# An eight-layer decoder kernel: norms inside the blocks of their stages, a rewritten convolution and wide attention, and another order of ScalarE's work in the head-mixing stage

### What is the reference?

```python
    x = x + _L0_xattn_ref(_layernorm(x, axis=-1), ctx_512, ...)
    x = x + _L0_ffn_ref(_layernorm(x, axis=-1), ...)      # f0: heads mixed within one position, 8 experts
    x = x + _L1_xattn_ref(_layernorm(x, axis=-1), ...)    # a1: 16 heads of 64
    x = x + _L1_ffn_ref(_layernorm(x, axis=-1), ...)      # f1: below
    x = x + _L2_xattn_ref(_layernorm(x, axis=-1), ...)    # a2: one head of 128
    x = x + _L2_ffn_ref(_layernorm(x, axis=-1), ...)      # f2: routed experts
    x = x + _L3_xattn_ref(_layernorm(x, axis=-1), ...)    # a3: 16 heads of 8
    x = x + _L3_ffn_ref(_layernorm(x, axis=-1), ...)      # f3: routed and shared experts

    def _L1_ffn_ref(x, w1, conv_w, conv_b, w2):           # act_quant: rows to 8 bits; weight_quant: -1, 0, 1
        h = bit_linear(x, w1)
        h = depthwise_conv1d(h.transpose(0, 2, 1), conv_w, conv_b)
        h = h.transpose(0, 2, 1)
        h = jax.nn.silu(h)
        return bit_linear(h, w2)

    def _L2_xattn_ref(query, key, value, Wq, bq, Wk, bk, Wv, bv):
        ...
        scores = jnp.einsum('bqe,bke->bqk', q, k)
        attn = jax.nn.softmax(scores, axis=-1)
        out = jnp.einsum('bqk,bke->bqe', attn, v)
        return out
```

### What does the change do?

- `layer_norm` and `moments` are gone as blocks. Their instructions are the first ones of the block of a2, f2, f3 (class `LayerNorm`) and f1; ScalarE's root comes first, the table load for the next function after it.
- f1: no general flow of stages any more. The weights' mean magnitudes are summed by ScalarE (`Abs` with accumulation), the rounding of the second weight is spread over other places, multiplication by the row scales goes by four pieces, the row maxima and the second quantisation by halves.
- a2: the output product takes the unnormalised values, the row sums are brought into columns, and the division is part of the last addition. The bias product is made early.
- f0: ScalarE makes both exponentials first, then `g.wqk`, then the first tile's turned values; `g.wvo` comes after the first tile's logits' input.
- `fill_pause` puts products of ones on ones, whose results nothing reads, on TensorE in f1 and a2.

```diff
-def layer_norm(nc, g, name, ahead):
-    with ExitStack() as c:
...
+def fill_pause(nc, g, bank, n):
+    for _ in range(n):
+        nc.tensor.matmul(bank[:, 0:P], g.ones[:, :], g.ones[:, :], start=True, stop=True)
...
+class LayerNorm:
+    def __init__(self, nc, g, stack, sem, name):
+        sb = lambda n, s: stack.enter_context(nc.sbuf_tensor(f"{name}_{n}", s, F32))
+        self.nc, self.g, self.stats, self.xn = nc, g, sb("stats", [P, NT, 6]), sb("xn", [P, NT, D])
+        self.stats_done, self.moments_done, self.std_done = sem("stats_done"), sem("moments_done"), sem("std_done")
+        self.rstd_done, self.xn_done, self.turned, self.xnT_done = sem("rstd_done"), sem("xn_done"), sem("xn_turned"), sem("xnT_done")
+    def by_vector(self, dve):
+        nc, g, stats = self.nc, self.g, self.stats
+        for t in range(NT):
+            nc.vector.bn_stats(stats[:, t, :], g.x[:, t, :]).then_inc(self.stats_done, 1)
+        for t in range(NT):
+            dve.wait_ge(self.stats_done, t + 1)
+            nc.vector.bn_aggr(g.mv[:, t, :], stats[:, t, :]).then_inc(self.moments_done, 1)
+        dve.wait_ge(self.std_done, 1)
+        nc.vector.reciprocal(g.rstd[:, :], g.std[:, :]).then_inc(self.rstd_done, 1)
+        dve.wait_ge(self.rstd_done, 1)
+        for t in range(NT):
+            nc.vector.tensor_scalar(self.xn[:, t, :], g.x[:, t, :], g.mv[:, t, 0:1], g.rstd[:, t:t + 1], ALU.subtract, ALU.mult).then_inc(self.xn_done, 1)
+    def root(self, act):
+        nc, g = self.nc, self.g
+        act.wait_ge(self.moments_done, NT)
+        nc.scalar.activation(g.std[:, :], g.mv[:, :, 1], ACT.Sqrt, bias=g.cols[:, 0:1]).then_inc(self.std_done, 1)
+    def turn(self, pe, bank):
+        for t in range(NT):
+            pe.wait_ge(self.xn_done, t + 1)
+            self.nc.tensor.transpose(bank[:, t * P:(t + 1) * P], self.xn[:, t, :], self.g.ident[:, :]).then_inc(self.turned, 1)
+    def turned_out(self, act, bank):
+        act.wait_ge(self.turned, NT)
+        self.nc.scalar.activation(self.g.xnT[:, 0, :], bank[:, 0:S], ACT.Copy).then_inc(self.xnT_done, 1)
...
-        layer_norm(nc, g, name + "n", ahead)
+        norm = LayerNorm(nc, g, c, sem, name)
+        xbo, rec2 = sb("xbo", [P, S]), sb("rec2", [P, QT])
...
+        PAUSE = {"F": 4, "Q1": 4, "Q2": 3}
...
+        bo_mm, bo_added, ps_x = sem("bias_made"), sem("bias_added"), ps_m[MB - 1]
+        ps_out = ps_s[0:QT]
...
+                if k in PAUSE or k == "M":
+                    fill_pause(nc, g, ps_s[0], PAUSE.get(k, 4 if op.get("first") else 1))
...
+                        pe.wait_ge(norm.xnT_done, 1)
...
                     elif k == "N":
                         pe.wait_ge(sv, op["s"] * SV + 2 * SV)
-                        rows_ = DC * PAIR
-                        for j in range(HG):
-                            r = nc.tensor.matmul(ps_w[rows_ * j:rows_ * j + rows_, 0:S], g.ones[:, 0:rows_], sum_v[:, op["par"], j * S:(j + 1) * S],
-                                                 start=True, stop=True)
+                        for q in range(QT):
+                            r = nc.tensor.matmul(ps_w[:, q:q + 1], sum_v[:, op["par"], q * P:(q + 1) * P], g.ones[:, 0:1], start=True, stop=True)
                     elif k == "O":
-                        pe.wait_ge(od, at(op, "od"))
+                        pe.wait_ge(ac, at(op, "ac"))
                         for q in range(QT):
-                            nc.tensor.matmul(ps_w[:, q * D:(q + 1) * D], g.ones[0:1, :], bo[:, :], start=True, stop=False)
-                            for gg in range(G):
-                                r = nc.tensor.matmul(ps_w[:, q * D:(q + 1) * D], on[:, gg, q * P:(q + 1) * P], wvo[:, gg, :],
-                                                     start=False, stop=gg == G - 1)
+                            r = nc.tensor.matmul(ps_out[q][:, 0:D], acc[:, q * P:(q + 1) * P], wvo[:, 0, :], start=True, stop=True)
                     r.then_inc(mj, 1)
+                    if k == "F":
+                        norm.turn(pe, ps_o)
+                        for q in range(QT):
+                            r = nc.tensor.matmul(ps_x[:, q * D:(q + 1) * D], g.ones[0:1, :], bo[:, :], start=True, stop=True)
+                        r.then_inc(bo_mm, 1)
...
+            norm.root(act)
             nc.scalar.activation(warm[:, :], g.ones[:, 0:1], ACT.Exp)
...
+                    norm.turned_out(act, ps_o)
...
+            norm.by_vector(dve)
+            dve.wait_ge(bo_mm, 1)
+            nc.vector.tensor_tensor(xbo[:, :], ps_x[:, 0:S], g.xb[:, 0, :], ALU.add).then_inc(bo_added, 1)
...
                 elif k == "ND":
                     dve.wait_ge(mj, at(op, "mj"))
-                    nc.vector.reciprocal(rec[:, :], ps_w[:, 0:S]).then_inc(mf, 1)
-                    dve.wait_ge(mf, at(op, "mf"))
-                    dve.wait_ge(ac, at(op, "ac"))
-                    nc.vector.tensor_tensor(on[:, op["g"], :], acc[:, :], rec[:, :], ALU.mult).then_inc(od, 1)
+                    nc.vector.reciprocal(rec2[:, :], ps_w[:, 0:QT]).then_inc(mf, 1)
                 elif k == "OD":
                     dve.wait_ge(mj, at(op, "mj"))
-                    xb = g.xb[:, 0, :]
-                    nc.vector.tensor_tensor(xb, ps_w[:, 0:S], xb, ALU.add).then_inc(mf, 1)
+                    dve.wait_ge(mf, at(op, "mf", 1))
+                    for q in range(QT):
+                        r = nc.vector.scalar_tensor_tensor(g.x[:, q, :], ps_out[q][:, 0:D], rec2[:, q:q + 1], xbo[:, q * D:(q + 1) * D],
+                                                           ALU.mult, ALU.add)
+                    r.then_inc(mf, 1)
...
-def moments(nc, g, name, ahead):
-    with ExitStack() as c:
...
-            exponents(0)
-            act.wait_ge(next_fold, 1)
-            for k in range(2):
-                r = nc.scalar.activation(g.wqk[:, k * 8:(k + 1) * 8, :, :],
-                                         ps_t[k][:, :].rearrange("p (h c) -> p h c", c=DC)[:, :, None, :].broadcast_to([P, 8, 2, DC]),
-                                         ACT.Copy, scale=next_scale)
-            r.then_inc(next_folded, 1)
-            exponents(1)
-            act.wait_ge(next_fold, 2)
-            for k in range(2):
-                for j in range(2):
-                    part = slice(j * DC, (j + 1) * DC)
-                    r = nc.scalar.activation(g.wvo[part, 4 * k:4 * k + 4, j, :], ps_q[k][part, :].rearrange("p (s d) -> p s d", d=D), ACT.Copy)
-            r.then_inc(next_folded, 1)
-            root_ready(nc, g)
...
+            exponents(0)
+            exponents(1)
+            queries_out()
+            turned_out(0)
+            root_ready(nc, g)
+            root_of_squares(0)
+            act.wait_ge(z2_turned, 1)
+            nc.scalar.activation(z2T[:, 0, :], ps_u[0][:, 0:P], ACT.Copy, scale=gamma2[:, 0:1]).then_inc(z2T_done, 1)
+            values_out()
+            turned_out(1)
+            root_of_squares(1)
...
+            fill_pause(nc, g, ps_u, 8)
+            pe.wait_ge(sized_up, 2)
+            nc.tensor.matmul(ps_y[:, 0:2], g.ones[:, :], wsum[:, :], start=True, stop=True).then_inc(mean_mm, 1)
+            fill_pause(nc, g, ps_u, 10)
+            pe.wait_ge(identb_done, 1)
+            pe.wait_ge(zi_done, 1)
+            for q in range(QT):
+                r = nc.tensor.transpose(ps_t[:, q * P:(q + 1) * P], zi[:, q, :], identb[:, :])
+            r.then_inc(turned, 1)
+            pe.wait_ge(diag_done, QT)
+            for q in range(QT):
+                r = nc.tensor.matmul(ps_b[:, q * P:(q + 1) * P], g.ones[:, :], diag[:, q, :], start=True, stop=True)
+            r.then_inc(turned, 1)
+            pe.wait_ge(xiT_done, 1)
+            pe.wait_ge(tern[0], 3)
+            for f in range(FC):
+                nc.tensor.matmul(ps_h[:, f * S:(f + 1) * S], wb[0][:, f * P:(f + 1) * P], xiT[:, :], start=True, stop=True).then_inc(up, 1)
+            fill_pause(nc, g, ps_u, 16)
+            for f in range(FC):
+                pe.wait_ge(shaped, f + 1)
+                for q in range(QT):
+                    c0 = f // HF * 512 + q * HF * P + f % HF * P
+                    r = nc.tensor.transpose(ps_u[:, c0:c0 + P], hs[:, f, q * P:(q + 1) * P], g.ident[:, :])
+                r.then_inc(back, 1)
+            pe.wait_ge(invb_done, 1)
+            fill_pause(nc, g, ps_b, 12)
+            for q in range(QT):
+                pe.wait_ge(hi_done, q + 1)
+                for f in range(FC):
+                    r = nc.tensor.transpose(ps_v[q][:, f * P:(f + 1) * P], hi[:, q, f * P:(f + 1) * P], identb[:, :])
+                r.then_inc(turned2, 1)
+            pe.wait_ge(tern[1], 3)
+            for q in range(QT):
+                pe.wait_ge(hiT_done, q + 1)
+                for f in range(FC):
+                    r = nc.tensor.matmul(ps_d[q][:, 0:D], hiT[:, q, f, :], wb[1][:, f * D:(f + 1) * D], start=f == 0, stop=f == FC - 1)
+                r.then_inc(down, 1)
...
+            def magnitudes(k):
```

(159 more changed lines are left out.)

211 lines of the change are left out of this document (42 added, 169 removed).

### Where does the old version spend its time?

How to read it: one execution, slowest core, us unless ns; L and a number is a source line. 1 busy time by engine, 2 the same in 40 slices (tenths; PEclk the granted TensorE clock), 3 DMA queues, 4 the chain that set the end, 5 groups by cost and what they waited for, 6 DMA issues and landing times. The chain is left out here.

```text
span 567.3 us, 10366 instructions; the slowest of 8 cores (562.5 to 567.3 us)
## 1 busy us (share of the span) xinstructions
PE 465.9 (82%) x3918; PEld 260.3 (46%) x3918; DVE 329.6 (58%) x728; ACT 306.8 (54%) x489; POOL 312.8 (55%) x241
## 2 busy tenths in 40 slices
PE   6899899767778999999999522575978997999586
PEld 4455445536323555555555312133654553555353
DVE  4588788066657555665550166323646985881374
ACT  5578788614313445554534214243557785986453
POOL 4899986035002887777878500040447999870034
PEclk7799999955569999999999755575889998999598
DMA  7200221050010000000000000001010002220000
GB/s 157 66 3 2 73 79 30 1 117 1 0 39 0 1 2 0 1 2 0 1 2 2 0 12 0 1 2 41 1 44 18 2 2 61 82 68 17 1 1 9
DMA packets 10107, 13.33 MB, mean 23 GB/s; under 512 B 3382, under 2 KB 5569, under 8 KB 9931
## 3 DMA queue, kind: packets, MB, share of 16 engines
q1 hardware_dynamic: 9899, 12.27, 8.3%
q10 hardware_dynamic: 160, 0.41, 0.4%
HBM read 12.54 MB, written 0.13 MB: 22 GB/s over the span
## 5 line engine op out<-in xcount | busy, mean ns | idle before, releaser
L749 DVE TENSOR_REDUCE a_mx<-a_ps_m 128x1 f32<-128x512 f32 x192 | 122.7, 685 | 36.5 <-PE a_ps_m L508 35.7
L636 ACT ACTIVATE a_prob<-a_ps_s 128x1024 f32<-128x1024 f32 (+1 forms) x112 | 105.2, 959 | 23.4 <-PE a_ps_s L465 20.4
L1386 DVE TENSOR_REDUCE a_mx<-a_ps_m 128x1 f32<-128x400 f32 (+1 forms) x128 | 68.9, 570 | 41.1 <-PE a_ps_m L1266 39.7
L1329 ACT ACTIVATE a_prob<-a_ps_s 128x1024 f32<-128x1024 f32 (+1 forms) x56 | 53.5, 961 | 52.2 <-PE a_ps_s L1243 52.0
L1436 POOL TENSOR_TENSOR a_sum_w<-a_sum_w,a_prob 128x1024 f32<-128x1024 f32 x32 | 75.2, 2352 | 8.7 <-ACT a_prob L1329 5.0
L508 PE MATMUL a_ps_m<-a_k,a_q 128*128 128x512 f16 (+1 forms) x256 | 70.7, 340 | 0.3 <-DVE a_mx L749 0.3
L465 PE MATMUL a_ps_s<-a_q,a_k 128*128 128x512 f16 (+1 forms) x208 | 63.5, 383 | 5.9 <-ACT a_prob L636 4.7
L485 PE MATMUL a_ps_o<-a_prob,a_v 128*9 128x128 f32 (+1 forms) x1664 | 55.3, 276 | 0.0
L485 PEld LDWEIGHTS a_ps_o<-a_prob,a_v 128*9 128x9 f32 (+1 forms) x1664 | 41.0, 91 | 17.5 <-issue 16.8
L1255 PE MATMUL a_ps_o<-a_prob,ctx_v 128*64 128x256 f32 (+1 forms) x416 | 48.7, 383 | 0.0
L1432 POOL TENSOR_TENSOR a_sum_w<-a_prob 128x1024 f32<-128x1024 f32 x8 | 18.8, 2345 | 47.2 <-ACT a_prob L1329 47.2
(11 more groups left out here) (381 smaller groups left out, 819.8 us busy)
## 6 DMA issues: line engine op xcount, KB each, us to landing
a_raw_w<-in_f_wg SPq DMA_DIRECT2D x7, 256.0 KB, 5.1
a_raw_w<-in_f_wu SPq DMA_DIRECT2D x7, 256.0 KB, 3.0
a_raw_w<-in_f_wd SPq DMA_DIRECT2D x7, 256.0 KB, 2.9
weights<-in_f_we SPq DMA_DIRECT2D x1, 512.0 KB
weights<-in_a_wq SPq DMA_DIRECT2D x1, 512.0 KB, 5.9
weights<-in_a_wo SPq DMA_DIRECT2D x1, 512.0 KB, 8.7
weights<-in_f_w SPq DMA_DIRECT2D x2, 256.0 KB, 2.7
ctx_v<-in_ctxV SPq DMA_DIRECT2D x1, 416.0 KB, 5.4
```

What stands on the lines that cost most here:

```text
L636: nc.scalar.activation(prob[0:n, m % PB, 0:width], op["slot"][0:n, 0:width], ACT.Exp).then_inc(ex, 1)
L749: nc.vector.reduce_max(mx[:, op["par"], op["j"], op["piece"]:op["piece"] + 1], bank[:, 0:n], AX.X).then_inc(mr, 1)
L1329: nc.scalar.activation(prob[0:n, m % PB, 0:width], ps_s[m % SB][0:n, 0:width], ACT.Exp).then_inc(ex, 1)
L1386: nc.vector.reduce_max(mx[:, op["q"], op["j"], op["piece"]:op["piece"] + 1], ps_m[(op["count"]["mm"] - 1) % MB][:, 0:n], AX.X).then_inc(mr, 1)
```

### How long did it take before?

| | before |
|---|---|
| median, us | 569.26 |
| the profiled execution: own time, us | 569.12 |
| its span on the slowest core, us | 567.3 |
| busy: PE / DVE / ACT / POOL, us | 465.9 / 329.6 / 306.8 / 312.8 |

### What happened to the run time?

Faster: a run takes 2.6% less time than it did.

The changed kernel takes 554.02 us (median of 4 runs, 552.71 to 556.64) beside 569.37 us for the kernel before; the ratio is 0.9737, with a 95% interval of 0.9706 to 0.9768. It is faster by 15.35 us, where 23 were forecast. The profiled execution took 554.74 us, with a span of 553.0 us on its slowest core, core 5.

What follows compares the result with a forecast made beforehand. The prediction took chains of short dependent steps to bound the kernel where the change acts. Its terms, 8.5 + 4 + 5 + 3 + 2.5 = 23 us, led from 569.3 to 546 us, between 539 and 554.

Steps and rivals of the forecast that it cites:

- Convolution stage: Convolution stage: earlier normalised rows, work taken off VectorE's chain and overlap by halves save 8.5 us together.
- The forecast's four pieces: Convolution stage: earlier start 3.7 us, two diagonals 0.5, second weight's rounding 1.3, overlap by halves about 3.5.
- End of the wide attention: Wide attention, reciprocal to addition's end: 5.75 us should become about 1.8 with a narrow reciprocal, gaining 4 us.
- Norms in their blocks: Wide attention and both expert stages: table load moved into the norm and no separate block's end, 5 us in all.
- Head-mixing stage: Head-mixing stage: moving the copies and table load ahead of the first tile's turned values should return 3 us.
- the clock term: Wide attention: fillings should keep TensorE's clock up, value products taking 0.65 us instead of 1.12; 2.5 us saved.
- way to a slower time: Fillings on TensorE's path, 14.6 us, and lower clock in the first expert stage, 18 us: about 579 us; slower 0.01.

### Why the forecast of 546 us was wrong: the chains paid as priced, the fillings cost instead of paying

The forecast was 546 us, between 539 and 554; 554.02 was measured, just outside. "Fillings" are products of ones on ones, whose results nothing reads, put on TensorE to keep its clock up. The direction was right, the gain was 15.35 us instead of 23.

**The main cause of the gain** is what was forecast: chains of short dependent steps lost steps. Without any filling product the kernel took 549.81 us, 19.6 below the 569.4 of before, where the forecast's terms without that for the clock add up to 20.5 (8.5 + 4 + 5 + 3). Of the four only the first was put back by itself; the others are read from the lengths of stages and steps. Term by term, as medians over the cores or on the core profiled:

- *Convolution stage, 8.5 us forecast.* With its fillings it gained 7.4 (29.4 to 22.0 us), without any 8.3. With the old convolution put back alone the stage took 29.7 us and the kernel 564.4. The largest piece is the start: the rows are normalised 1.28 us after the first statistics instead of 5.44, since the separate block with its meeting of all engines is gone and ScalarE sums the weights' magnitudes. 0.5 us were lost at the end, where ScalarE's root now ends after the residual. The forecast's four pieces for this stage (3.7, 0.5, 1.3 and 3.5) add up to 9.0 and not to 8.5.
- *End of the wide attention, 4 us forecast.* 4.24: from the complete sums to the residual 6.60 us became 2.36. The reciprocal of 256 columns (1.76 us) is now one of 2 columns (0.17 us).
- *Norms in their blocks, 5 us forecast for three stages.* The two expert stages gained 1.8 and 1.2 us. In the wide attention the 1.7 us turned into a loss of 0.7 (7.96 to 8.65 us from the statistics to the queries' copy); without fillings that piece took 5.84 us, a gain of 2.1, and the expert stages gained 1.5 and 1.2.
- *Head-mixing stage, 3 us forecast.* 3.0: VectorE's wait for the first tile's sum fell from 4.30 us to 0.97.

**The step that failed** is the clock term: fillings were to keep TensorE's clock up and to save 2.5 us in the wide attention, and what they cost stood at nothing in the sum. The clock did rise earlier there (10.3 to 10.9 us after the stage's first statistics on seven cores and 3.4 on one, against 19.7 to 20.8 before), and the sums were complete 8.28 us after the first exponential instead of 9.64. Against the kernel without fillings, where that step took 11.26 us, the last two steps up to the sums gained 3.3 us, so the clock's worth was not put too high; but the three steps before them lost 5.0. For the fillings stand in TensorE's order ahead of work that was ready: ten of them ahead of the first turning in the convolution stage (rounded rows at 328.00 us, turned at 331.23; some 1.9 us of it on the path, as the weight behind it is ready at 329.91), and in the wide attention four at its start (0.8 us), four ahead of the query product (2.0), four ahead of the first maxima (0.7) and one between any two maxima (from 0.49 us a maximum to 0.69). Taking all of them out made the kernel 4.2 us faster; run side by side on one chip, the changed kernel took 553.47 us, and without those in the wide attention and the ten in the convolution 549.93; by the medians of the cores 3.0 of these 3.5 us lie in the two stages (1.6 and 1.4). Instead of +2.5 the term was -3.5 to -4.2, which is 6 to 6.7 of the 7.65 us that were missing.

Behind it is a wrong price. The forecast named fillings on the path as its way to a slower time and took 0.215 us for each, from a group of 16 instructions in the trace. An fp32 product of the source is two TensorE instructions: 46 fillings in the convolution stage show as 92 records and 22 in the wide attention as 44. So a filling costs up to 0.52 us at the lower clock (2.08 us for four) and 0.23 at the higher (3.74 us for sixteen with the granted clock at 1.00); the ten ahead of the turning, during which the clock rose, took 0.35 each (3.46 us). Priced so, the ten ahead of the turning and the eight around the query product would have stood in the sum as 7.5 us of TensorE's time (3.46 + 2.08 + 1.92) close to the path; the sum had no such term.

**What was in no term.** The attention behind the routed experts, whose code is the same, took 1.2 us more (107.5 to 108.7). The clock explains it as far as the traces go, but this was not tried by itself: the granted clock of a core falls to the lower level once inside this stage, for a shorter or a longer time, or stays up throughout. Over all eight kernels traced here the 26 cores with the longer dip took 108.4 to 109.1 us, the 35 with the shorter one 106.8 to 108.0 but for one with 109.5, and the three without one 105.8, 105.8 and 107.0. In the stretch of eight us with its dip the granted clock was 0.79 before (core 5), 0.62 after (core 5), and 1.00 on core 1 before, where the stage took 105.8 us. Windows of these three stretches (the number behind POOL's is the clock):

```profile
475.70:483.70 8.00, 5.83 (x76) 2.87 (x79) 2.93 (x7) 5.82 (x9) 7.75 (x6) 0.79 0.34 98
...
463.80:471.80 8.00, 7.47 (x83) 3.63 (x84) 3.18 (x6) 5.50 (x9) 7.83 (x6) 0.62 0.28 88
...
474.70:482.70 8.00, 7.12 (x99) 3.72 (x103) 5.19 (x10) 7.63 (x12) 7.75 (x7) 1.00 0.32 94
```

What stays open is why the changed kernel met the longer dip on seven of eight cores, where the kernel before met it on none; the kernel without fillings met it on five.

**What was tried and fell.** It seemed enough to drop the ten ahead of the first turning, the four ahead of the query product and the four ahead of the first maxima, and to keep one between any two maxima. That kernel took 555.76 us and so gained nothing (1.7 more than the changed one, with intervals of the ratio that overlap). Its convolution stage was 1.6 us shorter, but its wide attention met the maxima with the clock at the lower level, where each came after 1.17 us, and took 32.5 us instead of 29.1. A filling on the path is paid at the clock that it meets.

### What carries over to other kernels?

Price a filling product like any other work: count its instructions in the trace, not in the source, take its duration at the lower clock, since that is where it is meant to run, and ask what will be ready behind it in TensorE's order. Fillings in a wait of TensorE cost nothing that showed here (36 left in the convolution stage, 549.93 us with them and 549.81 without any); where the work behind them is ready, they must win back their whole time by the clock, which they did not here. Steps taken off a chain of short dependent instructions were worth nearly what the rows said (19.6 us measured against 20.5 summed), the blocks with a meeting of all engines in front of a stage above all. But a shorter chain can meet a lower clock: without fillings the wide attention's step from the first exponential to the complete sums took 11.26 us instead of 9.64 for the same work, with a mean granted clock of 0.59 instead of 0.73.

### What did the runs show of the hardware that was not expected?

With the convolution stage of before put back and all else as changed, the same code, the wide attention, took 26.9 to 37.3 us on the cores of one execution, and it was the granted clock that differed: on core 0 it stood at 0.50, the lower level of 1.2 GHz, for four windows of 8 us in which TensorE's records fill 8.00, 8.00, 7.53 and 8.00 us, while on core 2 it was 0.78 in the first window and 1.00, the level of 2.4 GHz, in the next two. The Trainium skill, "TensorE: Matmul & The Clock Gate", Part 1, says that the default state is throttled and that activity releases the throttle, and that the point of the rise varies by about 500 ns with where the first product lands. That the point of the rise varies agrees with the traces, the size does not: counted from the stage's first statistics the clock rose after 3.4 us on one core (26.5 us for the stage) and after 10.3 to 10.9 on the others (29.0 to 29.4) in both executions of the changed kernel, and after 3.3 to 33.1 us behind the old convolution. What kept core 0 at the lower level that long is open; the ends of TensorE's records are modelled, so records without a break do not prove an engine without a pause. So fillings made the stage's time hang more on the clock: with all or part of them it lay between 26.5 and 37.3 us on the cores of four executions, without any between 25.7 and 28.4 on those of three. Even where the clock rose 3.4 us into the stage, the stage with all fillings took as long as it did without them when the clock rose after some 20 us (26.5 to 27.0 us against 26.9).
